# Moving square roots, score-weight folds and weight sums between the stages of a four-layer graph network

### What does this kernel compute?

```python
h = jnp.maximum(_layernorm(x, axis=-1), 0.0)
x = x + _L0_gnn_ref(h, adj, L0_gnn_W_seq, L0_gnn_a1, L0_gnn_a2, ...)
h = jnp.maximum(_layernorm(x, axis=-1), 0.0)
x = x + _L1_gnn_ref(h, adj, L1_gnn_W, L1_gnn_a1, L1_gnn_a2, ...)
h = jnp.maximum(_layernorm(x, axis=-1), 0.0)
x = x + _L2_gnn_ref(h, adj, L2_gnn_adj_scaling_factor, L2_gnn_weight, ...)
h = jnp.maximum(_layernorm(x, axis=-1), 0.0)
x = x + _L3_gnn_ref(h, adj, adj)
...
# in _L1_gnn_ref: the score of a head is a sum of its values, weighted by a1 or a2
Wh = jnp.einsum('nf,hfd->hnd', x, W)
e_src = jnp.einsum('hnd,hd->hn', Wh, a1)
e_dst = jnp.einsum('hnd,hd->hn', Wh, a2)
...
# in _L2_gnn_ref: the weights are normalised by their mean and deviation, then quantised
mean = jax.lax.stop_gradient(jnp.mean(weight))
std = jax.lax.stop_gradient(jnp.std(weight, ddof=1))
w_norm = (weight - mean) / std
weight_q = _weight_quant(w_norm, wgt_alpha, wb)
```

### Which lines change?

In the first stage the normalisation of a chunk is cut in two: `norm_begin` (statistics and variance) and `norm_end` (reciprocal and Newton step), one tile apart, with ScalarE's square root asked for right after the adjacency copy of the chunk before. The second layer's score weights are no longer folded there with GpSimd; VectorE multiplies and folds them in the fused stage, the first half before the first tile, the second after the second tile. The steps of the third layer's weight quantisation move from tiles 0 to 10 to tiles 6 to 16 of the fused stage.

```diff
 # prepare
-            for j in range(2):
-                sp.dma_start(av1[:, j, :], k.a[1][j].unsqueeze(0).to_broadcast([P, D])).then_inc(w1_in, 16)
...
-            pool.wait_ge(w1_in, 64)
-            for j in range(2):
-                if j:
-                    pool.wait_ge(w1_folded, j)
-                weighted(pool, w1_prod, k.w1, av1[:, j, :]).then_inc(w1_multiplied, 1)
...
-                if c + 1 < NC and s < 2:
-                    statistics(CH * (c + 1) + 2 * s)
-                    statistics(CH * (c + 1) + 2 * s + 1)
-                if c + 1 < NC and s == 1:
-                    norm(c + 1)
-                if t in (6, 10):
-                    j = (t - 6) // 4
-                    dve.wait_ge(w1_multiplied, j + 1)
-                    fold(dve, k.w1, k.heads[1], j, w1_prod).then_inc(w1_folded, 1)
+                if t == 0 or s == CH - 1 and c + 2 < NC:
+                    first = CH if t == 0 else CH * (c + 2)
+                    statistics(first)
+                    statistics(first + 1)
+                if s == 0 and c + 1 < NC:
+                    statistics(CH * (c + 1) + 2)
+                    statistics(CH * (c + 1) + 3)
+                    norm_begin(dve, k, c + 1, stats, stats_in, Chain(dve, ln, CHUNK_LN * (c + 1)))
+                if s == 1 and c + 1 < NC:
+                    norm_end(dve, k, c + 1, Chain(dve, ln, CHUNK_LN * (c + 1) + 1), sd_made)
                 group(t)
...
             def normed(t):
-                if t % CH == 0:
-                    root(t // CH)
+                act.wait_ge(ln, CHUNK_LN * (t // CH + 1))
...
+            root(0)
             for t in range(2):
                 normed(t)
             h_transposed(0)
             for t in range(NT):
                 straight(t)
+                if t % CH == 0 and t + CH < NT:
+                    root(t // CH + 1)
                 if t + 1 < NT:
                     h_transposed(t + 1)
...
-def chunk_norm(dve, k, c, stats, stats_in, did, sd_made, scale=None):
+def norm_begin(dve, k, c, stats, stats_in, did):
     cs = slice(CH * c, CH * c + CH)
     dve.wait_ge(stats, CH * c + CH)
     for t in range(CH * c, CH * c + CH):
         last = dve.bn_aggr(k.mv[:, t, :], k.bn6[:, t, :])
     last.then_inc(stats_in, 1)
     dve.wait_ge(stats_in, c + 1)
     did(dve.tensor_scalar(k.rv[:, cs], k.mv[:, cs, 1], EPS, None, ALU.add))
+
+
+def norm_end(dve, k, c, did, sd_made, scale=None):
+    cs = slice(CH * c, CH * c + CH)
+    rs, nm = k.rstd[:, cs], k.nmr[:, cs]
     dve.wait_ge(sd_made, c + 1)
     did(dve.reciprocal(rs, k.sd[:, cs]))
     newton(dve, did, rs, k.rv[:, cs], k.sd[:, cs])
...
 # middle
+        av = sb("av1", [P, 2, D], F32)
+        prod = k.abc[1][:].rearrange("p (k n) -> p k n", k=KT)
...
+            for j in range(2):
+                sp.dma_start(av[:, j, :], k.a[1][j].unsqueeze(0).to_broadcast([P, D])).then_inc(av_in, 16)
...
-                if n in (1, 3):
-                    pe.wait_ge(wsum if n == 1 else wsq, 1)
-                    pe.matmul(psS[:, n // 2:n // 2 + 1], k.ones[:], st[:, n - 1:n], start=True, stop=True).then_inc(wtot, 1)
+                if n in (8, 12):
+                    j = (n - 8) // 4
+                    pe.wait_ge(wsq if j else wsum, 1)
+                    pe.matmul(psS[:, j:j + 1], k.ones[:], st[:, 2 * j:2 * j + 1], start=True, stop=True).then_inc(wtot, 1)
...
-                if n == 3:
+                if n == 10:
                     act.wait_ge(wsteps, 2)
                     act.activation(sq[:], wt, ACT.Square, accum_out=st[:, 2:3]).then_inc(wsq, 1)
-                if n == 8:
+                if n == 14:
...
-            weight = {0: weight_sum, 2: weight_centred, 4: weight_variance, 8: weight_scaled, 9: weight_clipped, 10: weight_rounded}
+            weight = {6: weight_sum, 8: weight_centred, 12: weight_variance, 14: weight_scaled, 15: weight_clipped, 16: weight_rounded}
+
+            def score_weights(j):
+                weighted(dve, prod, k.w1, av[:, j, :]).then_inc(folded, 1)
+                dve.wait_ge(folded, 2 * j + 1)
+                fold(dve, k.w1, H, j, prod).then_inc(folded, 1)
+                dve.wait_ge(folded, 2 * j + 2)
 
             dve.reciprocal(k.den[:], k.den[:]).then_inc(inverted, 1)
+            dve.wait_ge(av_in, 32)
+            score_weights(0)
...
+                if n == 1:
+                    score_weights(1)
                 if n in weight:
                     weight[n]()
```

More of the change, by code:

```diff
@@ L127, in prepare @@
         hT = [sb(f"hT0_{s}", [P, KT, P], F32) for s in range(3)]
-        w1_prod = k.wout
-        av1 = k.rc[:].rearrange("p t q h -> p (t q h)").rearrange("p (j n) -> p j n", j=2)
         ps_a = [pb(f"adj_ps{s}", [P, HALF, P]) for s in range(2)]
@@ L139, in prepare @@
             sem(f"s_{n}") for n in ("a8_made", "marked", "g_done", "e_taken", "g_taken", "adj_turned", "adj_taken"))
-        folded, w1_in, w1_multiplied, w1_folded, a_out = (sem(f"s_{n}") for n in ("folded", "w1_in", "w1_multiplied", "w1_folded", "a_out"))
+        folded, w1_in, a_out = (sem(f"s_{n}") for n in ("folded", "w1_in", "a_out"))
         stats, stats_in, ln, sd_made = (sem(f"s_{n}") for n in ("stats", "stats_in", "ln", "sd"))
@@ L173, in _ @@
             sp.wait_ge(sc_in, 64)
+            sp.wait_ge(w1_in, 32)
             for s in range(3):
@@ L221, in transposed @@
                                          k.E[:, cols].unsqueeze(1).to_broadcast([P, HALF, P]), ALU.mult, ALU.add).then_inc(a_taken, 1)
-            def norm(c):
-                chunk_norm(dve, k, c, stats, stats_in, Chain(dve, ln, CHUNK_LN * c), sd_made)
             for t in range(CH):
                 statistics(t)
-            norm(0)
+            chunk_norm(dve, k, 0, stats, stats_in, Chain(dve, ln), sd_made)
             dve.wait_ge(wl_in, 64)
@@ L262, in root @@
                 act.activation(k.sd[:, cs], k.rv[:, cs], ACT.Sqrt).then_inc(sd_made, 1)
-                act.wait_ge(ln, CHUNK_LN * (c + 1))
             def normed(t):
-                if t % CH == 0:
-                    root(t // CH)
+                act.wait_ge(ln, CHUNK_LN * (t // CH + 1))
                 if t >= 2:
@@ L355 @@
 CHUNK_LN = 7
-def chunk_norm(dve, k, c, stats, stats_in, did, sd_made, scale=None):
+def norm_begin(dve, k, c, stats, stats_in, did):
     cs = slice(CH * c, CH * c + CH)
-    rs, nm = k.rstd[:, cs], k.nmr[:, cs]
     dve.wait_ge(stats, CH * c + CH)
@@ L374, in chunk_norm @@
     did(dve.scalar_tensor_tensor(nm, k.mv[:, cs, 0], -1.0, rs, ALU.mult, ALU.mult))
+def chunk_norm(dve, k, c, stats, stats_in, did, sd_made, scale=None):
+    norm_begin(dve, k, c, stats, stats_in, did)
+    norm_end(dve, k, c, did, sd_made, scale)
 def weighted(eng, prod, w, a):
@@ L740, in middle @@
         wsum, wsq, wtot, wsteps, wroot = (sem(n) for n in ("w_sums", "w_squares", "w_totals", "w_steps", "w_root"))
+        av_in, folded = sem("w1_av_in"), sem("w1_folded")
         wt = k.abc[0][:]
         sq = sb("wt_squares", [P, KT * D], BF16)
+        av = sb("av1", [P, 2, D], F32)
+        prod = k.abc[1][:].rearrange("p (k n) -> p k n", k=KT)
         st = sb("wstat", [P, 8], F32)
@@ L812, in value @@
                         pe.wait_ge(v_taken, 2 * (t - 1) + s + 1)
+                    else:
+                        pe.wait_ge(folded, 2 * s + 2)
                     for f in range(KT):
```

### What did one profiled run look like?

One profiled execution on the slowest core, in us unless ns is written; L12 is line 12 of the kernel. 1 busy time (PEld: TensorE's weight loads), 2 busy tenths in 40 slices (PEclk: granted clock), 3 DMA queues, 4 the chain that ended last, 5 costly groups with the idle time before them and its releaser, 6 DMA issues. The chain is left out here.

```text
span 1388.0 us, 42433 instructions
## 1 busy us (share of the span) xinstructions
PE 1265.2 (91%) x19442; PEld 985.6 (71%) x19442; DVE 950.1 (68%) x1250; ACT 815.2 (59%) x769; POOL 154.2 (11%) x155
## 2 busy tenths in 40 slices
PE   5785999999999987999599999995899699999998
PEld 4674999999999983667499999994454244444444
DVE  5776999999999965674699888874566576221111
ACT  4565999999999923554489998951574333000000
POOL 0110000000000003330000000004022353111100
PEclk9998999999999998999799999997899699999999
DMA  9753011111111001100101000104300000000111
GB/s 348 254 194 125 33 47 49 42 54 37 59 37 59 33 5 67 38 31 25 62 34 35 34 34 34 34 4 149 132 1 1 0 1 1 0 0 0 46 38 38
DMA packets 25529, 76.98 MB, mean 55 GB/s; under 512 B 2912, under 2 KB 5856, under 8 KB 20224
## 3 DMA queue, kind: packets, MB, share of 16 engines
q1 hardware_dynamic: 25360, 74.40, 15.0%
HBM read 61.61 MB, written 12.78 MB: 54 GB/s over the span
## 5 line engine op out<-in xcount | busy, mean ns | idle before, releaser
L558 ACT ACTIVATE neg<-abc,bc 128x2048 int8<-128x2048 f32 x282 | 536.5, 1988 | 5.8 <-PEq L417 5.8
L698 PE MATMUL att_ps<-pair,AT 128*128 128x66 f16 x4096 | 370.3, 192 | 12.9 <-DVE neg L615 12.6
L698 PEld LDWEIGHTS att_ps<-pair,AT 128*128 128x128 fp8e4 x4096 | 366.4, 98 | 15.8 <-issue 9.9
L700 PE MATMUL att_ps<-pair,neg 128*128 128x132 f16 x4096 | 370.7, 221 | 0.0
L700 PEld LDWEIGHTS att_ps<-pair,neg 128*128 128x128 fp8e4 x4096 | 367.8, 96 | 0.0
L694 PE MATMUL att_ps<-pair,pos 128*128 128x66 f16 x4096 | 263.0, 193 | 12.8 <-DVE pos L618 10.6
L694 PEld LDWEIGHTS att_ps<-pair,pos 128*128 128x128 fp8e3 (+1 forms) x4096 | 261.1, 97 | 14.3 <-issue 12.9
L694 PE MATMUL att_ps<-pair,neg 128*128 128x66 f16 x4096 | 262.8, 194 | 0.5 <-issue 0.5
L694 PEld LDWEIGHTS att_ps<-pair,neg 128*128 128x128 fp8e3 (+1 forms) x4096 | 261.3, 98 | 0.7 <-issue 0.7
L615 DVE TENSOR_TENSOR neg<-neg,AT 128x2048 int32<-128x2048 int32 (+1 forms) x104 | 220.5, 2121 | 0.3
L605 DVE TENSOR_SCALAR neg<-abc,bc 128x2048 uint8<-128x2048 f32 x102 | 129.3, 1280 | 0.0
(11 more groups left out here) (209 smaller groups left out, 1533.6 us busy)
## 6 DMA issues: line engine op xcount, KB each, us to landing
abc<-a_dram SPq DMA_DIRECT2D x24, 1024.0 KB, 4.7
abc<-in_adj SPq DMA_DIRECT2D x8, 1024.0 KB, 7.9
stage<-in_adj SPq DMA_DIRECT2D x8, 1024.0 KB, 5.6
X<-in_x SPq DMA_DIRECT2D x4, 1024.0 KB, 14.9
a_dram<-a SPq DMA_DIRECT2D x16, 256.0 KB, 5.6
x_dram<-x1b SPq DMA_DIRECT2D x16, 256.0 KB, 2.0
X<-x_dram SPq DMA_DIRECT2D x4, 1024.0 KB, 10.2
S<-a_dram SPq DMA_DIRECT2D x4, 1024.0 KB, 14.3
```

Of the source, the lines that this page charges most:

```text
L558: last = act.activation(neg[:, c, :].bitcast(I8), abc[h % 2][:], ACT.Sign, bias=k.bc[:, 0, c, h:h + 1])
L698: pe.matmul(ps[:, bank, o:o + 2 * W], k.AT8[:, c, cols].bitcast(FP8), pair[b][:, c, 0].rearrange("p l w -> p (l w)"), start=first, stop=la ...
L700: last = pe.matmul(ps[:, bank, o:o + 4 * W], neg[:, c, cols].bitcast(FP8), pair[b][:, c, 1:3].rearrange("p s l w -> p (s l w)"), start=Fal ...
```

### What were the times without the change?

| | |
|---|---|
| median of 3 runs | 1385.3 us (1381.98 to 1385.67) |
| the profiled execution's own time | 1389.93 us |
| its span | 1388.0 us |
| granted TensorE clock, mean | 0.957 of full speed |
| PE (TensorE matmul) busy | 1265.2 us, 91% |
| DVE (VectorE) busy | 950.1 us, 68% |
| ACT (ScalarE) busy | 815.2 us, 59% |
| POOL (GpSimd) busy | 154.2 us, 11% |

### What did the forecast say?

The prediction took TensorE to set the first stage's pace, with losses coming through VectorE. It summed 1385.3 - 15 (first stage) - 1 (fused stage) = 1369 us, between 1364 and 1376.

### Faster or slower?

Faster: a run takes 0.78% less time than it did.

The kernel after takes 1373.64 us (median of 4 runs, 1372.94 to 1373.80), the kernel before 1385.49 us in the same comparison (4 runs, 1381.98 to 1387.18): a ratio of 0.9922, with a 95% interval of 0.9901 to 0.9943. That is 11.9 us faster. The profiled execution of after took 1373.63 us, that of before 1389.93 us, so the two profiles differ by more than the medians do: their spans are 1371.8 and 1388.0 us.

A forecast was written before the change was run, and what follows sets the result against it.

The forecast's parts named there:

- The first stage's sum: First stage: TensorE's fourteen steps lose 16.2 us through VectorE; nearly all goes, 1 us comes back, net about -15.
- ScalarE's early wait: First stage: root ahead of ScalarE's copy of transposed tokens costs TensorE 0.5 us for each of two later chunks.
- The collision: First stage, second chunk: a 0.17-us VectorE operation lasted 4.38 us, read as colliding with GpSimd's multiplication of second-layer weights.
- The foldings: Both taken out of the first stage's loop, into the fused stage at 2.28 + 2.47 us each.
- The fused stage: Wait for weight squares (4.26 us) leaves the opening, two foldings come in: -1 to -2 at best, +2 worst, -1 likeliest.
- the late clipping of the weights: Fused stage: clipping the weights at the fifteenth token delays the last normalisation by an estimated 1.9 us.
- the base of the sum: The 1385.3 us from which the forecast subtracted 15 us for the first stage and 1 us for the fused stage.

### Why was the prediction right, and where it was off?

Forecast were 1369 us, between 1364 and 1376, and 94% for faster. Measured were 1373.64 us, 11.9 us faster.

**The main cause** is that VectorE no longer waits for ScalarE's square root in the loop that TensorE waits for. (TensorE needs a small matrix, the mark, from VectorE in every step of that loop.) With the normalisation cut in two and nothing else changed, the kernel took 1375.68 us, with the whole change 1374.50 us, and unchanged 1387.37 us, all on one chip: 11.7 of the 12.9 us come with the cut alone, and the 1.2 us between the two are less than the runs scatter. With everything but the cut, on another chip, the kernel took 1382.80 us, 6.8 less than unchanged. In the profiles the first stage is 14.98 us shorter with the whole change, from 127.59 to 112.61 us, and TensorE's fourteen steps there take 76.04 instead of 90.99 us. The cut wins more than the waits for the roots themselves, which held TensorE for 6.5 of the 16.0 us lost: 6.0 more were lost to VectorE operations that GpSimd's multiplication held, and 3.5 to the clock in steps behind waits. In the faster of two profiles of the cut alone next to nothing of these is left either; in the other a held mark still made TensorE wait 2.44 us.

**The first stage's sum was right.** It said 16.2 us lost, nearly all won back less 1 us for ScalarE's early wait: 15 us. The profile of after shows 14.98. The estimate of 0.5 us for each of two chunks, where ScalarE stands at the root ahead of its copy, was right as well: the two steps take 5.80 us instead of 5.34. It put the whole loss down to VectorE, though; 3.5 us of it were steps in which TensorE waited for nothing and its clock was low.

**The collision was read rightly.** The prediction took a 0.17-us VectorE operation that lasted 4.38 us for one held by GpSimd's multiplication. With those multiplications moved between two of VectorE's marks, and nothing else changed, the hold was gone, the first stage 9.4 us shorter, and the kernel took 1379.25 us instead of 1389.63. The 9.4 us are more than the 6.0 that the held operations cost, as the first step began 1.8 us earlier and a slow step of 1.75 us was missing, neither of which the edit explains. The parts do not add: the multiplications and foldings moved without the cut give 6.8 us (1382.80 against 1389.63), the cut alone 15.0 us on that chip and 11.7 on another, the whole change 11.9 to 12.9. With the cut, the small operations of the normalisation (the Newton step) run at 29 us, before GpSimd starts at 34.1 us, so the cut alone takes that collision away too. What may still meet GpSimd is a mark: in two profiles of the cut alone, one that started at 34.18 us lasted 4.55 us, one at 33.69 us lasted 0.28.

**The foldings were not a loss in the first stage.** The prediction counted on taking them out of the loop. With GpSimd's multiplications moved between two marks they stood in steps of 5.44 us, 0.1 above the undisturbed step. What looked like their cost in the profile of before was a held mark (2.00 us instead of 0.28) at one and a lower TensorE clock after a pause (0.83 over ten microseconds) at the other.

**The fused stage: the mechanisms were right, the gain was not there.** Forecast was -1 us, for a wait of 4.26 us for the squares of the third layer's weights that leaves the opening, against two foldings that come in; the stage went from 148.52 to 148.64 us. Its opening became 2.5 us shorter (the first transposition of second-layer tokens starts 38.3 us into the stage, 40.8 before), and the late clipping of the weights cost a wait of 1.88 us for the last normalisation, where 1.9 was estimated; where the other 0.7 us went was not traced. The wait of 4.26 us did not go either: one of 4.22 us, behind the second folding, stands in its place. Four profiles of the old code of this stage lie between 147.03 and 148.52 us, three of the new between 148.48 and 148.80, so the new one is no gain. The weight sums had to move once the foldings came in: with them back in the opening the stage took 153.08 us and the kernel 1379.08.

**The step that was off is the base of the sum.** The losses were read from a profiled run of 1389.93 us and subtracted from the median, 1385.3 us. From the profiled run the same sum, 16 us, gives 1373.9. That this meets the measured 1373.64 so closely is in part luck: the 1 us from the fused stage did not come, and 1.30 us came from the stages behind it, where nothing was changed. The 24 runs of the kernel before lie between 1381.52 and 1390.22 us, the 10 runs of after between 1372.94 and 1375.87. A profiled run from the upper part of a wide spread is likely to hold losses that the median run holds only in part. The clock goes with the spread: of the 20 runs of the kernel before whose granted clock was recorded, the seven under 1386 us had a mean of 0.959 or 0.960, and 12 of the 13 above it 0.955 to 0.958. What sets the clock is open. That the spread also comes from which VectorE operation GpSimd happens to meet fits the profiles, but no run here shows it for the timed executions.

### What carries over to other kernels?

When an engine asks another for a small result in a loop, ask several operations before it is needed, and look who stands behind the wait: here 3 us for a square root of four numbers a row held up TensorE through a mark. Subtract what a profile shows as lost from the profiled run's own time, and look at how widely the runs spread before taking the median as the base. Work taken off one stage must find a gap in the next: the foldings fit only because the weight sums made room, and that room was paid for at the other end.

### What did the runs show of the hardware?

GpSimd's multiplication of 128x2048 float32 from SBUF (4.5 us) held the VectorE operations that follow until it ended, all with their operands in SBUF: one of 128x4 lasted 4.38 us instead of 0.17, marks of 128x128 lasted 2.00 and 4.55 us instead of 0.28. An operation that takes its data from PSUM was not held: in the run with the multiplications moved, one of 2.35 us ran its usual time at 44.17 us, while GpSimd multiplied from 41.36 to 45.90. The Trainium skill, "SBUF — State Buffer", section "Who interferes with whom", says that a VectorE instruction with two SBUF inputs contends with a GpSimd instruction that reads SBUF. Of VectorE's two-port modes the same section of the Trainium skill says that whoever issues first gets the shared port pair for the whole instruction, and the other "fully blocks". The trace agrees, with the durations above: a mark has two SBUF inputs. It also works the other way round, after the change. Timelines of DVE and of POOL in the fused stage:

```profile
523.01 2.85 DVE L379 TENSOR_TENSOR abc<-w,av 128x2048 f32<-128x2048 f32 x1
```

```profile
522.44 1.27 POOL L774 TENSOR_TENSOR x1b<-X,b 128x512 f32<-128x512 f32 x1 [1.35 <-DVE X L926]
523.67 3.10 POOL L780 TENSOR_TENSOR o<-V,den 128x512 f32<-128x512 f32 x1
```

GpSimd's second operation took 3.10 us instead of 1.05 beside VectorE's multiplication, and that took 2.85 us instead of 2.28, as it began while GpSimd's first was still running.

The price of a pause is not fixed. The same product of eight matmuls, in the same code, after waits of 4.26 and 4.27 us, took 6.13 us in the profile of before and 4.50 in the first of the cut alone; undisturbed it takes 3.60 us. Timeline of PE, before and then the cut alone:

```profile
549.18 6.13 PE L797 MATMUL o_psO<-wout,o0T 128*128 128x512 f32 x8
```

```profile
539.60 4.50 PE L810 MATMUL o_psO<-wout,o0T 128*128 128x512 f32 x8
```

The granted clock over the eight microseconds from the end of the wait, before and then the cut alone:

```profile
547.80:555.80 8.00, 7.95 (x19) 4.32 (x20) 4.27 (x15) 3.88 (x5) 2.27 (x2) 0.60 0.10 35
```

```profile
538.20:546.20 8.00, 7.94 (x23) 4.46 (x24) 5.16 (x17) 4.71 (x8) 2.27 (x2) 0.80 0.10 35
```

A mean of 0.60 or 0.80 is a mix of 1.2 and 2.4 GHz: TensorE came back to the upper level later in one run than in the other. Shorter pauses had a price only at times: in three profiles (before, everything but the cut, and GpSimd's multiplications moved) a wait for a root left TensorE idle for 2.0 us eight times. Behind four of these waits the step took 7.06 to 7.11 us, partly at the lower level; behind the other four the clock stayed up, and the step took 5.44 us, or 7.13 where a mark was held.
